# Loading the two weight matrices of an expert under separate waits and semaphores

## The chip, the cores and the metric

One core of one Trainium2 chip runs the program. The metric is the device time of one execution in microseconds, and lower is better. The times of before are 905.05, 907.23 and 911.12 us, with a median of 907.23 us.

## The reference

The program is one decoder layer with the norms after the sublayers, in float32, over 32 sequences of 56 tokens (1792 tokens, width 128). It has three parts: a linear-recurrence attention with 16 heads, a cross-attention over 1500 context rows per sequence, and a block with ordinary attention followed by a mixture of eight experts. Only the mixture is touched by the change. For each token t it computes

```
logits = h @ gate_w + gate_b                     # h: layer norm of x, 128 wide
ew     = softmax over the two largest logits, 0 for the other six experts
hid_e  = relu(h @ W1[e] + b1[e])                 # W1[e]: 128 x 512
out_e  = hid_e @ W2[e] + b2[e]                   # W2[e]: 512 x 128
y      = x + sum over e of ew[t, e] * out_e      # e = 0..7
```

and the layer ends with a layer norm of y plus its input. The kernel computes all eight experts for all tokens and weighs them with ew.

## The kernel before

Every engine has its own program and they meet in semaphores. The mixture runs in 32 turns, numbered n. The 1792 tokens are four chunks of 448 columns, and one turn is one expert e on one chunk c. `turn_of` sets the order: turns 0 to 23 are experts 0 to 5, four chunks each, and turns 24 to 31 alternate between experts 6 and 7 (turn 24 is expert 6 on chunk 0, turn 25 expert 7 on chunk 0, and so on).

Work on an expert's first matrix. It is loaded into `w1r[e % 2]`, so experts e and e-2 share a slot. DVE (`upper(e)`, L1020) masks off its low bits into `w1m`, ACT (`upper_act(e)`, L703) rounds that into `w1h`, POOL (`lower(e)`, L493) writes the difference `w1r - w1m` into `w1l`. ACT and POOL wait for DVE's mask (`m_wm`) and, because `w1h` and `w1l` have two slots too, until PE is through with all hidden layers of expert e-2 (`m_hid`). The second matrix is loaded into `w2r[e % 2]` and used as it is.

PE's part of a turn. `hidden(n)` (L1435) waits for `w1h` and `w1l` of its expert (`m_wh`, `m_wl`) and makes 12 matmuls of 448 columns (L1445), which ACT turns into `hid` with bias and relu (L724). `outputs(n)` (L1449) waits for the expert's weights (`m_w`), for the relus, and from turn 5 on for the weighing of turn n-2 (`m_wt`), and makes 8 matmuls (four calls, L1458) into one PSUM bank. The order on PE in the steady part is hidden(n), outputs(n-1), hidden(n+1), outputs(n), and so on, so that hidden(25), the first of expert 7, stands right behind outputs(23), the last of expert 5, and outputs(25) stands behind hidden(26).

DVE's part. `weigh(n)` (L1153) multiplies the output of turn n by the tokens' weights `ewB` (L1161, `m_wt`) and adds it to `accT` (L1165, `m_acc`). `upper(e)` stands in the same queue: for e = 3 to 6 it comes before weigh(4e-5), and `upper(7)` comes between weigh(21) and weigh(22). ACT has `upper_act(7)` between the relus of turns 23 and 24. POOL has `lower(7)` as its next work after `lower(6)`.

SP's part. SP issues every load of the mixture, in the order of its loop over e = 2 to 7: it waits, loads the two matrices of expert e by `expert(e, u)` (L332 to L334), waits until the weighings of all turns of expert e-2 are done (`m_acc`), and loads the tokens' weights of expert e, 896 KB, into `ewB[e % 2]` (`weights_of_tokens`, L339). The waits ahead of the pair are that the loads of expert e-2 have landed (L348, `m_w`), that `lower(e-2)` is done with `w1r` (L349, `m_wl`), and that the outputs of all turns of expert e-2 are done with `w2r` (L350, `m_out`). Both matrices of a slot count on one semaphore, `m_w[u]`, 16 each, and both `upper` and `outputs` wait for the full 32.

Of the kernel before, what the change touches and what calls it, by code (L numbers as in the profile page):

```python
# [80 lines left out]
def turn_of(n):  # L81

    return (n // CH, n % CH) if n < (NE - 2) * CH else (NE - 2 + n % 2, (n - (NE - 2) * CH) // 2)


def out_bank(n):

    return (5, 6, 7)[n] if n < 3 else 5 + (n + 1) % 2


def build(nc, a, out):

    ctx = ExitStack()
    with ctx:
        def sb(name, shape, dtype=F32):
            return ctx.enter_context(nc.sbuf_tensor(name, shape, dtype))

        def sem(name):
            return ctx.enter_context(nc.semaphore(name))
# [31 lines left out]
        w1r = sb("w1r", [D, 2, FF]); w2r = sb("w2r", [128, 2, FC, D])  # L131
# [112 lines left out]
        c_ht = sem("c_ht"); c_hte = sem("c_hte"); c_xm = sem("c_xm"); c_xh = sem("c_xh"); c_xl = sem("c_xl"); c_gt = sem("c_gt"); c_lg = sem("c_lg"); c_acc = sem("c_acc")  # L244

        m_link = sem("m_link"); m_e = sem("m_e"); m_ew = sem("m_ew"); m_ewt = sem("m_ewt"); m_ewe = sem("m_ewe"); m_b2 = sem("m_b2"); m_ewk = sem("m_ewk"); m_ewb = [sem(f"m_ewb{u}") for u in range(2)]
        m_b1 = sem("m_b1"); m_acc0 = sem("m_acc0"); m_w = [sem(f"m_w{u}") for u in range(2)]; m_hid = sem("m_hid"); m_relu = sem("m_relu")
        m_out = sem("m_out"); m_acc = sem("m_acc"); m_wm = sem("m_wm"); m_wh = sem("m_wh"); m_wl = sem("m_wl");m_wt = sem("m_wt"); f_tr = sem("f_tr"); f_add = sem("f_add")
        f_st = sem("f_st"); f_mv = sem("f_mv"); f_ln = sem("f_ln"); f_rs = sem("f_rs")
        f_y = sem("f_y")  # L250
# [18 lines left out]
        def _(sp):  # L269
# [59 lines left out]
            w1_v = a[F + "W1"]  # L329
            w2_v = a[F + "W2"].rearrange("e (c f) d -> e f c d", f=128)  # L330

            def expert(e, u):  # L332
                sp.dma_start(w1r[:, u, :], w1_v[e]).then_inc(m_w[u], 16)
                sp.dma_start(w2r[:, u], w2_v[e]).then_inc(m_w[u], 16)  # L334

            expert(0, 0)
            expert(1, 1)

            def weights_of_tokens(e):  # L339
                sp.dma_start(ewB[:, e % 2, :], ewk[e].unsqueeze(0).broadcast_to([128, NTOK])).then_inc(m_ewb[e % 2], 16)  # L340
# [4 lines left out]
            weights_of_tokens(0)  # L345
            weights_of_tokens(1)
            for e in range(2, NE):
                sp.wait_ge(m_w[e % 2], 32 * (e // 2))  # L348
                sp.wait_ge(m_wl, e - 1)  # L349
                sp.wait_ge(m_out, CH * (e - 1))  # L350
                expert(e, e % 2)
                sp.wait_ge(m_acc, (e - 1) * CH)
                weights_of_tokens(e)
            oflat = out.rearrange("b n d -> (b n) d").rearrange("(i p) d -> p i d", p=TP)
# [441 lines left out]
        def _(dve):  # L796
# [223 lines left out]
            def upper(e):  # L1020

                u = e % 2
                dve.wait_ge(m_w[u], 32 * (e // 2) + 32)
                if e >= 2:
                    dve.wait_ge(m_wh, e - 1)
                    dve.wait_ge(m_wl, e - 1)
                dve.tensor_scalar(w1m[:, u, :].bitcast(I32), w1r[:, u, :].bitcast(I32), UPPER, None,  # L1027
                                  ALU.bitwise_and).then_inc(m_wm, 1)
# [70 lines left out]
            for e in range(2):  # L1099
                upper(e)  # L1100
# [75 lines left out]
            weigh(0)  # L1176
            weigh(1); weigh(2)
            upper(2)
            weigh(3); weigh(4)
            for n in range(6, NE * CH):  # L1180
                if n % CH == 0 and n < (NE - 2) * CH:
                    upper(n // CH + 1)
                if n == (NE - 2) * CH - 1:
                    upper(NE - 1)
                weigh(n - 1)
                if n > (NE - 2) * CH + 2 and n % 2 == 1:
                    last_sums((n - (NE - 2) * CH) // 2 - 1)
# [9 lines left out]
        def _(pe):  # L1197
# [250 lines left out]

            def outputs(n):  # L1449
                e, c = turn_of(n)  # L1450
                pe.wait_ge(m_w[e % 2], 32 * (e // 2) + 32)
                pe.wait_ge(m_relu, FC * (n + 1))
                if n == 2:
                    pe.wait_ge(m_ewe, CH)
                elif n >= 3:
                    pe.wait_ge(m_wt, n - 2 if n < 5 else n - 1)
                for f in range(FC):
                    mm = pe.matmul(ps[:, out_bank(n), 0:CW], w2r[:, e % 2, f, :], hid[:, n % 2, f, :], start=(f == 0), stop=(f == FC - 1))  # L1458
                mm.then_inc(m_out, 1)
# [136 lines left out]
            pe.wait_ge(c_y, NT)  # L1596
            pe.wait_ge(c_pte, NT)
            outputs(0)
            hidden(2)
            outputs(1)  # L1600
            pe.wait_ge(m_ew, 1)
            spread_pe(0)
            spread_pe(1)
            hidden(3)
            for c in range(2, CH):
                pe.wait_ge(m_ewe, c - 1)
                spread_pe(c)
            outputs(2)
            second_bias_pe(0)
            hidden(4)  # L1610
# [35 lines left out]
```

## Time and profile before

| | |
|---|---|
| median of three runs | 907.23 us |
| the profiled execution | 910.17 us |
| its span, first to last instruction | 908.2 us |
| mean granted clock of TensorE over the span | 0.909 of full speed |
| PE busy with matmuls over the span | 779.3 us (86%) |
| mixture's turns on PE | about 697 to 899 us of the span |

The three runs lie 2.2 us below and 3.9 us above their median. The profiled execution is 2.94 us above that median; 1.97 us of its time lie outside its span. The span is counted from its first instruction, and all times named below are positions in it. A matmul at full clock (2.4 GHz) and one at half clock (1.2 GHz) are told apart by the duration of a group of the same matmuls and by the granted clock of a stretch.

### The profile page before, as it was taken

To read this page: it belongs to the slowest core of one execution; us is meant where nothing else is said; L and a number is where in the kernel's file an instruction comes from. 1 tells how busy PE (TensorE), PEld (TensorE's weight loads), DVE (VectorE), ACT (ScalarE), POOL (GpSimd) and SP (SyncE) were. 2 spreads that over 40 slices of the span, in tenths; PEclk is the share of its full clock that TensorE was granted. 3 is DMA by queue.
4 is the path that set the end of the run, shared out by engine and by line. 5 is a ranking of instruction groups with operands and counts; after the bars stand their busy time and mean duration, and the time that the engine had idled before them with its cause. 6 is when DMAs were issued, how large, how long until landed. Compare 5 with 4: busy or idle time off the path is not lost. (4 is left out here: it accounts for less than half of the span.)

```text
span 908.2 us, 16015 instructions
## 1 busy us (share of the span) xinstructions
PE 779.3 (86%) x6308; PEld 529.1 (58%) x6308; DVE 572.8 (63%) x992; ACT 266.2 (29%) x488; POOL 340.8 (38%) x432
## 2 busy tenths in 40 slices
PE   6979889898998968987989988577677899999796
PEld 3669777655444347964555555355555656776573
DVE  5445988999998965655776774388884322322234
ACT  2900000000000014532443444134444344444241
POOL 7213656666675743830211211434544000000014
PEclk9866999999999998977999999679975899999898
DMA  3000000000000038042878851000000032122101
GB/s 75 1 1 1 1 1 1 0 1 1 0 0 1 0 90 190 23 111 56 193 166 188 192 114 36 1 1 2 2 0 1 1 110 101 64 65 64 64 10 31
DMA packets 27781, 44.48 MB, mean 49 GB/s; under 512 B 12491, under 2 KB 21373, under 8 KB 27715
## 3 DMA queue, kind: packets, MB, share of 16 engines
q1 hardware_dynamic: 27715, 43.56, 19.2%
q8 instruction: 46, 0.75, 0.4%
q14 instruction: 20, 0.16, 0.1%
HBM read 41.66 MB, written 1.89 MB: 48 GB/s over the span
## 5 line engine op out<-in xcount | busy, mean ns | idle before, releaser
L436 POOL TENSOR_TENSOR early<-R 128x128 f32<-128x128 f32 (+6 forms) x112 | 168.8, 1507 | 121.4 <-DVE R L912 116.6
L1269 PE MATMUL ps<-early,head_win 128*128 128x64 f32 (+6 forms) x448 | 136.1, 432 | 13.9 <-DVE R L865 12.9
L1259 PE MATMUL ps<-R,blockones 128*128 128x8 f32 (+54 forms) x440 | 123.7, 408 | 18.1 <-DVE R L841 12.6
L1259 PEld LDWEIGHTS ps<-R,blockones 128*128 128x128 f32 x440 | 78.6, 215 | 59.7 <-DVE R L841 38.7
L1269 PEld LDWEIGHTS ps<-early,head_win 128*128 128x128 f32 x448 | 80.6, 214 | 50.6 <-POOL early L436 18.1
L1458 PE MATMUL ps<-hid,w2r 128*128 128x448 f32 x256 | 102.4, 543 | 1.6 <-DVE qx L1170 0.9
L724 ACT ACTIVATE hid<-ps,b1e 128x448 f32<-128x448 f32 x128 | 76.5, 635 | 85.8 <-PE ps L1445 85.8
L912 DVE TENSOR_TENSOR R<-R 128x16 f32<-128x16 f32 (+54 forms) x110 | 86.8, 790 | 4.0 <-DVE R L906 0.3
L906 DVE TENSOR_TENSOR R<-ps,R 128x16 f32<-128x16 f32 (+54 forms) x110 | 67.7, 615 | 24.1 <-PE ps L1259 23.9
L1458 PEld LDWEIGHTS ps<-hid,w2r 128*128 128x128 f32 x256 | 48.4, 191 | 40.7 <-issue 39.1
L841 DVE TENSOR_TENSOR R<-R 128x16 f32<-128x16 f32 (+54 forms) x110 | 68.7, 625 | 3.8
L615 ACT ACTIVATE R<-R 128x256 f32<-128x256 f32 (+5 forms) x6 | 5.7, 951 | 212.7 <-DVE R L865 212.7
L1369 PE MATMUL ps<-R,qtr 32*56 32x384 f32 x1024 | 60.6, 545 | 4.6 <-DVE R L936 4.2
L1445 PE MATMUL ps<-xh,w1h 128*128 128x448 f32 x128 | 58.9, 460 | 5.4 <-POOL w1l L501 5.4
L1161 DVE TENSOR_TENSOR R<-ps,R 128x448 f32<-128x448 f32 x32 | 19.9, 623 | 68.5 <-PE ps L1458 60.7
L1400 PE MATMUL ps<-R 125*56 125x128 f32 x768 | 52.0, 278 | 12.8 <-ACT R L666 12.8
L501 POOL TENSOR_TENSOR w1l<-w1r,R 128x512 fp32r<-128x512 f32 x8 | 10.2, 1274 | 138.0 <-DVE R L1027 138.0
L936 DVE STREAM_TRANSPOSE R<-R 128x1536 f32<-128x1536 f32 x32 | 56.4, 1767 | 0.1
L1400 PEld LDWEIGHTS ps<-R 125*56 125x56 f32 x768 | 40.3, 129 | 22.6 <-ACT R L666 20.1
L1445 PE MATMUL ps<-xh,w1l 128*128 128x448 f32 x128 | 49.3, 385 | 0.0
L1445 PE MATMUL ps<-xl,w1h 128*128 128x448 f32 x128 | 49.0, 383 | 0.0
L537 POOL TENSOR_TENSOR R<-R,small 120x896 f32<-120x896 f32 x16 | 27.1, 1694 | 52.7 <-DVE small L1094 52.7
(249 smaller groups left out, 1236.0 us busy)
## 6 DMA issues: line engine op xcount, KB each, us to landing
R<-in_ctx SPq DMA_DIRECT2D x16, 1344.0 KB
R<-ewk SPq DMA_DIRECT2D x8, 896.0 KB, 4.4
qtr<-qkeep SPq DMA_DIRECT2D x64, 56.0 KB, 3.9
R<-in_ctx SPq DMA_DIRECT2D x16, 156.0 KB
w1r<-in_L_ffn_W SPq DMA_DIRECT2D x8, 256.0 KB, 2.7
w2r<-in_L_ffn_W SPq DMA_DIRECT2D x8, 256.0 KB, 3.2
res<-in_x SPq DMA_DIRECT2D x1, 896.0 KB, 6.5
qkeep<-qx SPq DMA_DIRECT2D x8, 112.0 KB, 2.2
```

The costliest lines, as they stand in the source:

```text
L436: nc.gpsimd.tensor_tensor(o, K[:, bs, 0:W], Q[:, bs, t:t + 1].broadcast_to([128, HB, W]), ALU.mult).then_inc(s_Tq, 1)
L724: nc.scalar.activation(hid[:, n % 2, f, :], ps[:, 1 + f, 0:CW], ACT.Relu, bias=b1e[:, e % 2, f:f + 1]).then_inc(m_relu, 1)
L841: dve.tensor_tensor(Tw[:, half, 0:HB * t].rearrange("p (b j) -> p b j", j=t), K[:, bs, 0:t], Wv[:, bs, t:t + 1].broadcast_to([128, HB, t]) ...
L906: dve.tensor_tensor(x.rearrange("p (c b j) -> p c b j", c=2, j=t), ps[:, 2 * half:2 * half + 2, 0:GB * t].rearrange("p c (b j) -> p c b j" ...
L912: dve.tensor_tensor(K[:, bs, 0:t], K[:, bs, 0:t], x.rearrange("p (b j) -> p b j", j=t), ALU.subtract).then_inc(s_K, 1)
L936: dve.transpose(cT[:, i % 2, b].rearrange("p c k n -> p (c k n)"), ctxr[:, i % SLOTS, b, :]).then_inc(b_tr, 1)
L1259: mm = pe.matmul(ps[:, 2 * half + c, 0:GB * t], blockones[:, :], Tw[:, half, c * GB * t:(c + 1) * GB * t], start=True, stop=True)
L1269: mm = pe.matmul(ps[:, 4 + 2 * half + c, 0:GB * W], head_win[:, (7 - t % T8) * H:(15 - t % T8) * H], Tq[:, half, t % 2, c * GB * W:(c + 1) ...
L1369: pe.matmul(ps[64 * b:64 * b + NS, g, 0:SW], qtr[rs, w, k, b * NS:(b + 1) * NS], cT[rs, w, b, :, k, :], start=(k == 0), stop=(k == 3 and g ...
L1400: mm = pe.matmul(ps[64 * b:64 * b + NS, 7, 0:D], pxT[0:CR, j % 2, c * QP + 64 * b:c * QP + 64 * b + NS], ctxr[0:CR, j % SLOTS, b, c * D:(c ...
L1445: mm = pe.matmul(ps[:, 1 + f, 0:CW], w[:, e % 2, f * 128:(f + 1) * 128], x[:, c * CW:(c + 1) * CW], start=(part == 0), stop=(part == 2))
L1458: mm = pe.matmul(ps[:, out_bank(n), 0:CW], w2r[:, e % 2, f, :], hid[:, n % 2, f, :], start=(f == 0), stop=(f == FC - 1))
```

## The change

The pair function `expert` becomes two functions, `first_matrix` and `second_matrix`. The second matrix gets a semaphore pair of its own, `m_wo`. In SP's loop the first matrix is issued behind the wait on `m_wl` alone, the second behind the wait on `m_out` as before; the wait on the landing of expert e-2's loads is taken out. `upper` waits for the first matrix alone, `outputs` for the second alone. The order of everything else in SP's queue stays. The loads of experts 0 and 1 stay in their order.

```diff
+        m_wo = [sem(f"m_wo{u}") for u in range(2)]
...
-            def expert(e, u):
-                sp.dma_start(w1r[:, u, :], w1_v[e]).then_inc(m_w[u], 16)
-                sp.dma_start(w2r[:, u], w2_v[e]).then_inc(m_w[u], 16)
-
-            expert(0, 0)
-            expert(1, 1)
+            def first_matrix(e):
+                sp.dma_start(w1r[:, e % 2, :], w1_v[e]).then_inc(m_w[e % 2], 16)
+
+            def second_matrix(e):
+                sp.dma_start(w2r[:, e % 2], w2_v[e]).then_inc(m_wo[e % 2], 16)
+
+            for e in range(2):
+                first_matrix(e)
+                second_matrix(e)
...
             for e in range(2, NE):
-                sp.wait_ge(m_w[e % 2], 32 * (e // 2))
                 sp.wait_ge(m_wl, e - 1)
+                first_matrix(e)
                 sp.wait_ge(m_out, CH * (e - 1))
-                expert(e, e % 2)
+                second_matrix(e)
                 sp.wait_ge(m_acc, (e - 1) * CH)
                 weights_of_tokens(e)
...
             def upper(e):
                 u = e % 2
-                dve.wait_ge(m_w[u], 32 * (e // 2) + 32)
+                dve.wait_ge(m_w[u], 16 * (e // 2) + 16)
...
             def outputs(n):
                 e, c = turn_of(n)
-                pe.wait_ge(m_w[e % 2], 32 * (e // 2) + 32)
+                pe.wait_ge(m_wo[e % 2], 16 * (e // 2) + 16)
```

## Rows read from the trace of the kernel before

**Rows 1.** The page: busy time of the engines over the span; the granted clock by slice.
```profile
PE 779.3 (86%) x6308; PEld 529.1 (58%) x6308; DVE 572.8 (63%) x992; ACT 266.2 (29%) x488; POOL 340.8 (38%) x432
PEclk9866999999999998977999999679975899999898
```

**Rows 2.** Waits, 690 to 909 us: who waited for whom, total us, times, longest us.
```profile
DVE R L1027 <- DMA w2r<-in_L_ffn_W: 44.1, 5, 13.1
...
PE ps L1445 <- POOL w1l L501: 5.4, 1, 5.4
```

**Rows 3.** The chain that ended last, 720 to 909 us: start us, us, what.
```profile
839.46 3.01 PE ps L1458 x8
842.47 2.43 PE ps L1445 x12
844.89 3.02 PE ps L1458 x8
...
847.99 0.33 SPq L333
...
848.36 3.10 DMA w2r<-in_L_ffn_W
...
851.48 0.44 DVE R L1027
...
851.98 1.28 POOL w1l L501
...
853.31 4.85 PE ps L1445 x12
858.15 3.48 PE ps L1458 x8
861.64 2.42 PE ps L1445 x12
```

**Rows 4.** Stretches: window, us, busy of PE, PEld, DVE, ACT, POOL, clock, DMA, GB/s.
```profile
752.00:841.00 89.00, 89.00 (x328) 61.60 (x327) 23.90 (x36) 42.29 (x75) 5.10 (x4) 1.00 0.21 65
...
848.00:853.30 5.30, 0.00 (x0) 0.00 (x0) 1.79 (x3) 1.36 (x3) 1.27 (x1) 0.89 0.32 99
853.30:861.10 7.80, 7.79 (x20) 5.75 (x21) 1.68 (x3) 3.91 (x7) 0.00 (x0) 0.64 0.33 120
861.10:895.00 33.90, 33.90 (x131) 23.55 (x130) 10.99 (x30) 14.28 (x24) 9.00 (x12) 1.00 0.06 14
```

**Rows 5.** Order of time on SP's queue: start us, us, what was issued.
```profile
831.99 0.33 SPq L340 DMA_DIRECT2D R<-ewk  x1
...
848.36 0.43 SPq L334 DMA_DIRECT2D w2r<-in_L_ffn_W  x1
855.15 0.33 SPq L340 DMA_DIRECT2D R<-ewk  x1
```

**Rows 6.** Order of time on DVE: start us, us, what, idle before and its releaser.
```profile
830.69 1.27 DVE L1165 TENSOR_TENSOR R<-R 128x448 f32<-128x448 f32 x1
...
837.73 0.62 DVE L1165 TENSOR_TENSOR R<-R 128x448 f32<-128x448 f32 x1
851.48 0.43 DVE L1027 TENSOR_SCALAR R<-w1r 128x512 int32<-128x512 int32 x1 [13.12 <-DMA w2r<-in_L_ffn_W]
```

**Rows 7.** Order of time on ACT (L709, L715).
```profile
840.22 0.19 ACT L709 COPY b1e<-prep 128x4 f32<-128x4 f32 x1
851.94 0.62 ACT L715 CAST w1h<-R 128x512 fp32r<-128x512 f32 x1 [11.53 <-DVE R L1027]
```

**Rows 8.** Order of time on POOL (L501).
```profile
808.79 1.28 POOL L501 TENSOR_TENSOR w1l<-w1r,R 128x512 fp32r<-128x512 f32 x1 [20.74 <-DVE R L1027]
```

**Rows 9.** Loads of w1r, from issue to landing.
```profile
DMA to landing us min/median/max: 2.6/2.7/3.6
```

**Rows 10.** Loads of w2r, from issue to landing.
```profile
DMA to landing us min/median/max: 3.0/3.2/3.9
```

**Rows 11.** Loads of the tokens' weights (ewk), from issue to landing.
```profile
DMA to landing us min/median/max: 4.2/4.4/6.3
```

More of the change, by code:

```diff
@@ L246, in build @@
         m_link = sem("m_link"); m_e = sem("m_e"); m_ew = sem("m_ew"); m_ewt = sem("m_ewt"); m_ewe = sem("m_ewe"); m_b2 = sem("m_b2"); m_ewk = sem("m_ewk"); m_ewb = [sem(f"m_ewb{u}") for u in range(2)]
-        m_b1 = sem("m_b1"); m_acc0 = sem("m_acc0"); m_w = [sem(f"m_w{u}") for u in range(2)]; m_hid = sem("m_hid"); m_relu = sem("m_relu")
+        m_b1 = sem("m_b1"); m_acc0 = sem("m_acc0"); m_w = [sem(f"m_w{u}") for u in range(2)]; m_wo = [sem(f"m_wo{u}") for u in range(2)]; m_hid = sem("m_hid"); m_relu = sem("m_relu")
         m_out = sem("m_out"); m_acc = sem("m_acc"); m_wm = sem("m_wm"); m_wh = sem("m_wh"); m_wl = sem("m_wl");m_wt = sem("m_wt"); f_tr = sem("f_tr"); f_add = sem("f_add")
```

## The prediction

> **What bounds the kernel now.** I read the page first: PE is busy for 86% of the span, and the granted clock dips in several slices, one of them late [rows 1]. The change touches only the experts' loads, so the question is where PE waits for something that descends from such a load. The list of waits of the mixture answers it [rows 2]. DVE's masking (L1027) waits five times for a pair of loads, 44.1 us in all, but PE's hidden matmuls (L1445) wait for what comes of it only once, 5.4 us. So four of these five waits are paid by engines with time to spare, and one by PE as well. The chain of waits shows which [rows 3]: PE runs without a gap up to 847.91 (844.89 + 3.02, the outputs of turn 23), then the chain leaves PE, goes through SP's issue of the pair of expert 7, the landing of its second matrix, the mask on DVE and the difference on POOL, and comes back to PE at 853.31 with hidden(25), the first turn of expert 7. The stretches show what follows [rows 4]: the mean granted clock is 1.00 from 752 to 841, 0.89 in the pause, 0.64 from 853.3 to 861.1 and 1.00 again behind that. After the pause PE is at the lower level (1.2 GHz) for a while.
>
> Why this pair alone is exposed: SP issues expert e's pair when expert e-2's last outputs are done. For e = 2 to 6 the first use is several turns away, but the last two experts alternate, so hidden(25) stands directly behind the outputs that the pair waited for.
>
> **The change part by part.**
>
> *The first matrix of expert 7 moves forward.* It now needs only that POOL's difference of expert 5 is done, which in before ended at 810.07 [rows 8], and that SP gets to it. SP's queue ahead of it holds the wait for the weighing of turn 19 and the load of the tokens' weights of expert 6. In before that load went out at 831.99 [rows 5], held by the weighing that ended at 830.69 + 1.27 [rows 6], which was itself behind a mask that waited for its pair. So 832.3 (831.99 + 0.33) is the latest issue of the first matrix, 15.7 us ahead of the 847.99 of before [rows 3]. It may come some 4 us earlier, as that mask no longer waits; I don't need that.
>
> *Does it arrive in time?* It stands behind 896 KB of tokens' weights on the same queue. No row shows the two one behind the other, so I bound it. From below: it lands as if alone, 2.6 us [rows 9], at 834.9. From above: it waits for the slowest landing of the tokens' weights, 6.3 us [rows 11], and then takes the slowest of its own, 3.6 us, 842.2 in all. I take the medians one after the other, 4.4 + 2.7, so 839.4.
>
> *The three steps behind it.* DVE comes to the mask of expert 7 when weighing 21 ends, 837.73 + 0.62 = 838.35 [rows 6]. ACT and POOL must also wait until hidden(23) is done, 839.46, where the outputs of turn 22 begin [rows 3]; ACT's bias copy ends at 840.41 [rows 7]. With the landing at 839.4, mask (0.44), difference (1.28) and the gaps of about 0.1 give about 841.2; ACT's 0.62 is beside POOL's. From the latest landing, 842.2, the two are ready at 844.0. PE needs them at 847.91. So both bounds leave at least 3.9 us and the pause of 5.4 us goes: **-5.4 us**.
>
> *The slow matmuls after it.* Twelve hidden matmuls took 4.85 us instead of 2.43, and the eight of the outputs 3.48 instead of 3.01 [rows 3]: 2.42 + 0.47 = **-2.9 us** if the clock stays up. It was at 1.00 through 89 us in which PE was busy all the time [rows 4], and with the pause gone nothing here interrupts PE. Checked as a whole: hidden(24) began at 842.47 and hidden(26) at 861.64, 19.17 us apart; a turn is 844.89 - 839.46 = 5.43, two are 10.87. The difference is **8.3 us**.
>
> Here a rule can be weighed. The row shows one execution, in which the twelve hidden matmuls and part of the outputs ran at the lower level. The Trainium skill (TensorE: Matmul & The Clock Gate, "What's actually happening") says the number of slow matmuls at a warm-up varies from run to run of the same kernel. By the row the sum is 8.3; by the rule it is 5.4 and something that differs between executions. The row is one execution, so it neither shows nor denies that.
>
> *The second matrix of expert 7 stays where it was*, behind outputs(23), at about 848.0, no longer behind the first. Its user comes sooner: hidden(25), outputs(24) and hidden(26) now run from 847.91 for 2.43 + 3.01 + 2.43, so outputs(25) begins at 855.78 instead of 864.06. With 3.0 to 3.9 us [rows 10] it lands by 851.9. Cover of 3.9 us, cost nothing; without cover PE would pause there.
>
> *The tokens' weights of expert 7* went out at 855.15 [rows 5], held by a weighing that stood behind the late mask. That weighing now ends 1.3 us after outputs(23), at 849.2. The load lands 4.2 to 6.3 us later [rows 11], by 855.5; weighing 25 wants it when outputs(25) ends, 858.8. Cost nothing.
>
> *The other experts.* The masks of experts 3 to 6 lose their waits on DVE [rows 2], and ACT and POOL go earlier with them. PE waited for none of them, so 0. The wait taken out of SP's queue was for loads that had landed long before: 0. The two added semaphores and the split waits add a few instructions on SP beside waits of many microseconds; from below 0, from above one issue of 0.33 [rows 3] in each of six rounds, all off PE's path: 0. The loads of experts 0 and 1 don't change order: 0.
>
> *The tail* behind the last outputs hangs on PE alone and moves forward with it.
>
> **Sum.** -5.4 - 2.9 = -8.3 us, from 910.17 to 901.9 in the profiled execution. That execution is 2.94 us above the median of the runs; taking the same 8.3 off 907.23 gives **898.9**, 0.91% less.
>
> **Rivals.**
>
> *A. The pause goes, but a usual execution of before lost less to the clock than this one.* For it: in the pause the mean clock is 0.89 [rows 4], so if it fell once, the lower level held for about 1.2 of its 5.3 us (2 x 0.11 x 5.3); the fall came close before PE resumed, and an execution in which it came that much later would lose only the 5.4. Against: the one trace at hand has it. Time: 907.23 - 5.4 = 901.8. It is the skill's rule above, taken as a mechanism of this kernel.
>
> *B. The second matrix or the tokens' weights become the late load.* They are now needed 8.3 us sooner. If both crowd one queue and the second matrix is delayed by a whole load of the tokens' weights, 3.9 + 6.3 = 10.2 us, it lands at 858.2: PE pauses 2.4 us, with up to 2.9 more for the clock. Time 901.3 to 904.2. Against: it is issued first.
>
> *C. The change doesn't do what it says:* the first matrix is still late, because something ahead of it on SP holds it until outputs(23). The code order and 831.99 [rows 5] speak against it; it needs a landing after 846.1 (847.91 - 1.8). Time about 907.
>
> *D. Slower: PE's clock.* The pause of before divides PE's busy run. If the chip cuts the clock in the longer unbroken run, each turn at 1.2 GHz costs the doubled time of its matmuls, up to 5.43 us more. It decides from the second turn on (8.3 / 5.43 = 1.5): four such turns give 898.9 + 21.7 = 920.6. Against: 1.00 held over 89 us without a pause and over 33.9 us later [rows 4].
>
> **How the numbers follow.** Forecast 0.62, A 0.22, B 0.06, C 0.06, D 0.04. The runs of before spread from 2.2 below to 3.9 above their median. The low end is 898.9 less 2.2 and about 1 for a larger clock loss, 895.5; the high end is A's 901.8 with most of that upward spread, 905. C and D are left out, and a little of each tail. A measurement of this kernel can tell about 1%, which is 9.1 us; the forecast is 0.8 short of that, so it falls beyond in some four of ten of its own cases (0.25), in a few of A's (0.02), and otherwise within. Faster 0.28, within 1% 0.68, slower 0.04.
>
> **What would show it.** In the changed trace the wait of L1445 for POOL's `w1l` is gone, L1458 of turn 23 and L1445 of turn 25 touch, and the clock is 1.00 from 752 to 895. SP issues w1r of expert 7 between 827 and 833, right behind the tokens' weights, and w2r near 848. L1027 of expert 7 runs within 838 to 843 and no longer waits for w2r. Wrong would be: PE waiting at L1458 for w2r (B), w1r of expert 7 issued near 848 (C), or a clock below 1.00 between 752 and 895 without a pause (D).

## The result, and the profile after

The changed kernel takes 899.57 us (median of 12 runs, 897.13 to 905.87) against 909.79 us for the kernel before (12 runs beside it, 905.05 to 912.28). The ratio is 0.9903 with a 95% interval of 0.9878 to 0.9929, so 0.7 to 1.2% faster. The prediction was 898.9 us with a gain of 8.3 us; 0.97% of 909.79 is 8.8 us.

The profiled execution has a span of 895.3 us, 12.9 less than that of before, which is more than the change brought. To take the difference apart I use a mark that every profile has: the first matmul with the second bias (`second_bias_pe`), which stands between outputs(2) and hidden(4). None of the moved loads has landed by then: the first of them is issued at 724.37 here, 0.15 us ahead of the mark, and lands 6.2 us later. The mark starts at 729.16 in the profile of before and at 724.52 here, so 4.6 us of the 12.9 come from earlier work that both kernels share. From the mark to the end of the span before takes 179.04 us and after 170.78, **8.26 us** less.

In the lines below PE is TensorE with its matmuls, PEld its loading of weights, DVE VectorE, ACT ScalarE, POOL GpSimd, and SP the engine that issues the loads. Line numbers after the change are three higher than before: L1448 is hidden, L1461 outputs, L1030 the mask, L504 POOL's difference. The chain of waits of the changed kernel, start us, us, what, from hidden(24) on:

```profile
837.81 2.43 PE ps L1448 x12
840.24 3.01 PE ps L1461 x8
843.25 2.43 PE ps L1448 x12
845.67 3.01 PE ps L1461 x8
848.68 2.43 PE ps L1448 x12
851.11 3.01 PE ps L1461 x8
```

This answers to [rows 3]. The chain no longer leaves PE: hidden(25) begins at 843.25, where outputs(23) end, and takes 2.43 us. From hidden(24) to hidden(26) it is now 848.68 - 837.81 = 10.87 us instead of 19.17.

The same piece as stretches (window, us, busy of PE, PEld, DVE, ACT, POOL, clock, DMA, GB/s), for [rows 4]:

```profile
747.90:843.30 95.40, 95.40 (x350) 65.62 (x350) 22.95 (x40) 44.22 (x80) 6.40 (x5) 1.00 0.19 61
843.30:848.70 5.40, 5.40 (x21) 3.75 (x20) 1.23 (x2) 2.38 (x4) 0.00 (x0) 1.00 0.60 211
848.70:882.10 33.40, 33.40 (x129) 23.24 (x129) 11.00 (x30) 14.28 (x24) 8.99 (x12) 1.00 0.06 16
```

The granted clock is 1.00 (2.4 GHz) from end to end. What SP issued, for [rows 5]:

```profile
822.86 0.33 SPq L343 DMA_DIRECT2D R<-ewk  x1
823.23 0.43 SPq L333 DMA_DIRECT2D w1r<-in_L_ffn_W  x1
843.28 0.38 SPq L336 DMA_DIRECT2D w2r<-in_L_ffn_W  x1
844.59 0.33 SPq L343 DMA_DIRECT2D R<-ewk  x1
```

Expert 7's first matrix leaves right behind the tokens' weights of expert 6, 20 us ahead of hidden(25); the second leaves as outputs(23) end. Landing of the first matrices, then of the second ones, for [rows 9, 10]:

```profile
DMA to landing us min/median/max: 4.2/5.1/6.2
```
```profile
DMA to landing us min/median/max: 2.6/2.8/4.4
```

The first matrices land later after their issue than before (5.1 us in the median instead of 2.7), and that costs nothing. They stand behind other loads now: expert 7's landed 6.2 us after its issue, 0.6 us behind the tokens' weights issued 0.4 us ahead of it, while the same load with none just ahead of it took 2.6 us in the run with the late first matrix below. DVE, ACT and POOL for expert 7, for [rows 6 to 8]:

```profile
833.62 0.42 DVE L1030 TENSOR_SCALAR R<-w1r 128x512 int32<-128x512 int32 x1
```
```profile
835.66 0.61 ACT L718 CAST w1h<-R 128x512 fp32r<-128x512 f32 x1
```
```profile
834.95 1.27 POOL L504 TENSOR_TENSOR w1l<-w1r,R 128x512 fp32r<-128x512 f32 x1 [15.86 <-PE ps L1448]
```

The mask runs as soon as weighing 21 is through, and POOL's releaser is PE's hidden(23) instead of the mask: the wait for the load is gone from this piece. Both copies are ready by 836.3, 7 us before PE wants them.

The positions that the prediction named as signs are those of the trace before. Moved by the 4.64 us by which this execution is ahead at the mark, the first matrix of expert 7 goes out at 827.87, its mask runs at 838.26 and the second matrix goes out at 847.92, all as named.

### The profile page after: what moved, and what is told of

Read it like the earlier page. It is cut to its first block and busy times, and to the rows that moved or that the text cites. A ratio compares the mean times of both kernels' runs of the same rounds, so it can differ in the third digit from the quotient of the medians.

```text
span 895.3 us, 16009 instructions
## 1 busy us (share of the span) xinstructions
PE 767.9 (86%) x6308; PEld 519.4 (58%) x6308; DVE 569.7 (64%) x992; ACT 265.5 (30%) x488; POOL 340.6 (38%) x432
## 5 line engine op out<-in xcount | busy, mean ns | idle before, releaser
L1272 PE MATMUL ps<-early,head_win 128*128 128x64 f32 (+6 forms) x448 | 134.6, 427 | 13.9 <-DVE R L868 12.9
L1262 PE MATMUL ps<-R,blockones 128*128 128x8 f32 (+54 forms) x440 | 121.6, 402 | 18.8 <-DVE R L844 13.3
L1262 PEld LDWEIGHTS ps<-R,blockones 128*128 128x128 f32 x440 | 76.5, 210 | 60.6 <-DVE R L844 39.9
L1272 PEld LDWEIGHTS ps<-early,head_win 128*128 128x128 f32 x448 | 78.5, 208 | 51.1 <-POOL early L439 18.2
L1461 PE MATMUL ps<-hid,w2r 128*128 128x448 f32 x256 | 103.5, 548 | 1.6 <-DVE qx L1173 0.9
L1461 PEld LDWEIGHTS ps<-hid,w2r 128*128 128x128 f32 x256 | 48.7, 192 | 41.3 <-issue 39.8
L504 POOL TENSOR_TENSOR w1l<-w1r,R 128x512 fp32r<-128x512 f32 x8 | 10.2, 1276 | 126.2 <-DVE R L1030 110.4
L1448 PE MATMUL ps<-xh,w1h 128*128 128x448 f32 x128 | 57.5, 449 | 0.0
L1448 PE MATMUL ps<-xh,w1l 128*128 128x448 f32 x128 | 47.7, 373 | 0.0
L1448 PE MATMUL ps<-xl,w1h 128*128 128x448 f32 x128 | 47.3, 370 | 0.0
```

Of the source, the lines that this page charges most:

```text
L1262: mm = pe.matmul(ps[:, 2 * half + c, 0:GB * t], blockones[:, :], Tw[:, half, c * GB * t:(c + 1) * GB * t], start=True, stop=True)
L1272: mm = pe.matmul(ps[:, 4 + 2 * half + c, 0:GB * W], head_win[:, (7 - t % T8) * H:(15 - t % T8) * H], Tq[:, half, t % 2, c * GB * W:(c + 1) ...
L1448: mm = pe.matmul(ps[:, 1 + f, 0:CW], w[:, e % 2, f * 128:(f + 1) * 128], x[:, c * CW:(c + 1) * CW], start=(part == 0), stop=(part == 2))
```

## The experiments

One theory stood against four rivals. **T1**, that of the prediction: PE's one pause ahead of hidden(25), with the clock loss behind it, is the whole gain. By clock loss I mean the time that the matmuls right behind a pause take beyond their usual 2.43 and 3.01 us. **Rivals**: that the masks no longer standing on DVE for experts 3 to 6 bring something (T2), that the clock dip has another cause or is unusual (T3), that the split semaphores and not the time of issue do it (T4), that the first matrix needs more of its lead than the prediction's limit says (T5). All medians are of runs beside runs of the kernel before on the same chip, whose medians there were 909.1 and 909.2 us; a ratio is not the quotient of two medians.

**Expert 7 alone.**
```diff
                 sp.wait_ge(m_wl, e - 1)
+                if e < NE - 1:
+                    sp.wait_ge(m_out, CH * (e - 1))
                 first_matrix(e)
                 sp.wait_ge(m_out, CH * (e - 1))
```


> The changed kernel, but only expert 7's first matrix goes out early; those of experts 2 to 6 wait for the outputs of expert e-2 as in the kernel before. Theory T1 (PE's one pause ahead of hidden(25) is the whole gain): same time as the changed kernel, 8.3 us under the kernel before (ratio 0.991), hidden(25) directly behind outputs(23). Rival T2 (masks that no longer stand on DVE for experts 3 to 6 also bring something): only part of the gain, ratio 0.993 or more.

Measured: 900.62 us, ratio 0.9897 (0.9862 to 0.9932). From the mark to the end 170.82 us, as in the changed kernel (170.78). Here DVE's mask of expert 6 waits for its load again (hidden is L1450, outputs L1463, the mask L1032):

```profile
831.83 0.43 DVE L1032 TENSOR_SCALAR R<-w1r 128x512 int32<-128x512 int32 x1 [6.95 <-DMA w1r<-in_L_ffn_W]
...
841.10 0.42 DVE L1032 TENSOR_SCALAR R<-w1r 128x512 int32<-128x512 int32 x1
```

The second of these lines is the mask of expert 7, which waits for nothing. PE does not notice either; outputs(23) and hidden(25) touch:

```profile
847.72 3.01 PE ps L1463 x8
850.72 2.43 PE ps L1450 x12
```

One moved load of six carries everything; T2 is out.

**All but expert 7.**
```diff
                 sp.wait_ge(m_wl, e - 1)
+                if e == NE - 1:
+                    sp.wait_ge(m_out, CH * (e - 1))
                 first_matrix(e)
```


> The reverse: the first matrices of experts 2 to 6 go out early, that of expert 7 waits for the outputs of turn 23 as before; the semaphores are split. T1: the pause is there again. The mask waits for the first matrix alone, so it lands 2.7 instead of 3.1 + 0.4 us after the first issue and the pause is about 4.6 instead of 5.4 us; gain 0.8 us (ratio 0.999), clock loss behind the pause still about 2.9. T2: several us of gain, ratio 0.997 or less.

Measured: 907.22 us, ratio 0.9977 (0.9953 to 1.0001). The chain (start us, us, what; the mask is L1032, POOL's difference L506):

```profile
844.21 3.02 PE ps L1463 x8
...
847.30 2.72 DMA w1r<-in_L_ffn_W
...
850.04 0.44 DVE R L1032
...
850.54 1.28 POOL w1l L506
...
851.87 4.85 PE ps L1450 x12
856.71 3.37 PE ps L1463 x8
```

The pause is back at 4.6 us (847.23 to 851.87) with the slow matmuls behind it. From the mark to the end it is 178.22 us, 0.8 less than before, as expected: the mask waits for the first matrix instead of the second, and the second is issued 0.4 us later and takes 0.4 longer. The times alone would not exclude the 0.997 of T2; the pause in the trace and the run before this one do.

**Split semaphores only.**
```diff
                 sp.wait_ge(m_wl, e - 1)
-                first_matrix(e)
                 sp.wait_ge(m_out, CH * (e - 1))
+                first_matrix(e)
                 second_matrix(e)
```


> The changed semaphores and waits of the users (mask for the first matrix, outputs for the second), but both matrices of every expert are issued behind the outputs of expert e-2 as before. T1 (the moment of issue is what counts): the pause shrinks from 5.4 to about 4.6 us, clock loss stays, 0.8 us under the kernel before (ratio 0.999). Rival T4 (it is the landing of the second matrix that the mask waited for): most of the 8.3 us, ratio 0.992.

Measured: 907.20 us, ratio 0.9994 (0.9960 to 1.0028); T4 is out. From the mark to the end it is 177.12 us, 1.9 less than before and not the 0.8 expected. The pause was 4.7 us, as expected. The clock loss was not (hidden is L1448, outputs L1461; chain, then the stretches of the pause and behind it):

```profile
847.42 3.02 PE ps L1461 x8
...
855.16 4.00 PE ps L1448 x12
859.16 3.01 PE ps L1461 x8
```
```profile
850.40:855.10 4.70, 0.02 (x1) 0.00 (x0) 1.73 (x3) 1.31 (x3) 1.26 (x1) 0.95 0.39 112
855.10:862.10 7.00, 6.94 (x21) 5.06 (x22) 1.74 (x3) 3.94 (x7) 0.01 (x1) 0.79 0.40 133
```

The twelve matmuls behind the pause took 4.00 us, so 1.6 over 2.43, and the outputs nothing more; I had expected 2.9. The pause repeats to 0.1 us between the two runs that shortened it, the clock loss does not.

**The pause filled.** The kernel before, its loads unchanged, with 24 matmuls in PE's pause whose result nothing uses:
```diff
             for n in range(5, NE * CH):
+                if n == (NE - 2) * CH + 1:
+                    for k in range(24):
+                        pe.matmul(ps[:, 7, 0:CW], w1h[:, 0, 0:128], xh[:, 0:CW], start=True, stop=True)
                 hidden(n)
```


> The kernel before with 24 extra matmuls of 448 columns (24 x 0.2025 = 4.9 us at full clock) into an unused bank, on PE between outputs(23) and hidden(25); their result isn't used, the loads stay as before. T1 says two terms, 5.4 for the pause and 2.9 for the clock behind it: hidden(25) starts when the difference of expert 7 is ready, as before, but its 12 matmuls take 2.43 instead of 4.85 us and the outputs behind it 3.01 instead of 3.48, so 2.9 us under the kernel before (ratio 0.997), 5.4 over the changed one. Rival T3 (the clock dip has another cause than the pause, or usual runs don't have it): as the kernel before, ratio 1.000.

Measured: 906.44 us, ratio 0.9973 (0.9944 to 1.0002); from the mark to the end 176.50 us, 2.5 less than before. The chain (lines as in the kernel before):

```profile
841.33 3.02 PE ps L1458 x8
...
844.79 3.17 DMA w2r<-in_L_ffn_W
...
849.83 2.70 PE ps L1445 x12
852.52 3.01 PE ps L1458 x8
```

The stretches of the same kernel, up to hidden(25) and behind its start:

```profile
844.40:849.80 5.40, 4.79 (x24) 4.11 (x22) 1.78 (x3) 1.35 (x3) 1.28 (x1) 1.00 0.33 97
849.80:855.50 5.70, 5.67 (x21) 4.01 (x22) 1.70 (x3) 3.47 (x7) 0.00 (x0) 1.00 0.46 161
```

hidden(25) still starts 5.5 us late (849.83 instead of 844.35), but PE is idle for 0.6 us of that only, the clock stays at 1.00 (2.4 GHz) and the slow matmuls are gone. With PE kept busy the dip is gone, so PE's being idle was its cause, and the first half of T3 is out; whether the dip is usual, the next runs show. The twelve matmuls behind the 0.6 us took 2.70 us, 0.27 over 2.43 at a clock of 1.00: that much of what I count as clock loss is the price of starting again and not of the clock. It is most of why 2.5 us came back and not 2.9. The timed ratio agrees with the expected 0.997, but its interval reaches 1.0002, so the times alone do not show a gain of this size.

**The kernel before, twice more,** for its profile and with no edit.

> The kernel before, once more, for its profile. T1: the pause of 5.4 us ahead of hidden(25) is the same; if the clock loss is a fixed consequence it is 2.9 us again, if it varies between executions (rival A of the prediction) it lies between 0 and about 3.

> As before_again_1: a third profile of the kernel before. Pause 5.4 us; clock loss 2.9 us if fixed, anything from 0 to about 3 if it varies.

Measured: one time each, 912.91 and 907.23 us. The chain of the first, then of the second:

```profile
847.66 3.02 PE ps L1458 x8
...
856.05 4.85 PE ps L1445 x12
860.89 3.44 PE ps L1458 x8
```
```profile
842.49 3.02 PE ps L1458 x8
...
851.03 4.76 PE ps L1445 x12
855.78 3.01 PE ps L1458 x8
858.79 2.44 PE ps L1445 x12
```

The pause of the second and what follows it, as stretches:

```profile
845.50:851.00 5.50, 0.00 (x0) 0.00 (x0) 1.77 (x3) 1.34 (x3) 1.27 (x1) 0.79 0.32 95
851.00:858.80 7.80, 7.77 (x21) 5.85 (x22) 1.70 (x3) 3.93 (x7) 0.00 (x0) 0.71 0.30 120
```

The pauses are 5.4 and 5.5 us; the clock loss is 2.42 + 0.43 = 2.85 us in the first and 2.33 in the second. With the 2.9 of [rows 3] and the 2.8 and 1.6 of the two experiments that kept a pause, the loss was there in five profiles of five, between 1.6 and 2.9 us; some 0.27 of it would be the new start, if that costs here what it cost behind the filled pause. That settles the other half of T3. The moment of the fall to 1.2 GHz moves: reckoned as in rival A, from the mean clock in the pause (0.79 here, 0.89 in [rows 4], 0.95 with split semaphores), it lay 0.5 to 2.3 us ahead of PE's next matmul. What sets it stays open.

**The first matrix of expert 7 late, but one turn ahead of before.**
```diff
                 sp.wait_ge(m_wl, e - 1)
+                if e == NE - 1:
+                    sp.wait_ge(m_out, CH * (e - 1) - 1)
                 first_matrix(e)
```


> The changed kernel, but expert 7's first matrix is issued behind the outputs of turn 22, one turn (5.43 us) ahead of where the kernel before issued it. T1 with the prediction's limit (landing 1.8 us ahead of hidden(25) is enough): it lands 2.7 us after the end of outputs(22), 2.7 us ahead of the end of outputs(23), so POOL's difference is ready about 0.9 us before PE needs it: no pause, time as the changed kernel (0.991). Rival T5 (the early issue needs more of the lead that the change gives, for instance because DVE is then busy weighing): a pause of 1 us or more and the clock loss, ratio 0.993 or more.

Measured: 901.58 us, ratio 0.9909 (0.9880 to 0.9937); mark to end 170.74 us, as the changed kernel. SP's issue, the mask, POOL's difference, and on PE outputs(23) with hidden(25):

```profile
841.95 0.33 SPq L333 DMA_DIRECT2D w1r<-in_L_ffn_W  x1
```
```profile
844.55 0.43 DVE L1032 TENSOR_SCALAR R<-w1r 128x512 int32<-128x512 int32 x1 [6.79 <-DMA w1r<-in_L_ffn_W]
```
```profile
845.05 1.29 POOL L506 TENSOR_TENSOR w1l<-w1r,R 128x512 fp32r<-128x512 f32 x1 [21.90 <-DVE R L1032]
```
```profile
844.29 3.01 PE ps L1463 x8
847.30 2.43 PE ps L1450 x12
```

The difference is ready at 846.34, and hidden(25) began at 847.30 without a pause: 0.96 us to spare where 0.9 was expected. So the 20 us of lead in the changed kernel are far more than needed; one turn earlier is enough, and T5 is out.

**The second matrix of expert 7 behind its tokens' weights.**
```diff
                 sp.wait_ge(m_out, CH * (e - 1))
-                second_matrix(e)
+                if e < NE - 1:
+                    second_matrix(e)
                 sp.wait_ge(m_acc, (e - 1) * CH)
                 weights_of_tokens(e)
+                if e == NE - 1:
+                    second_matrix(e)
```


> The changed kernel, but expert 7's second matrix goes out behind its tokens' weights, so behind 896 KB on the same queue. Tests the cover of 3.9 to 4.7 us that the prediction gave the second matrix. Tokens' weights issue 1.35 us after outputs(23) and land 5.5 us later by the changed kernel's median; the second matrix, if it lands 2.8 us behind them, comes 9.6 us after outputs(23), and outputs(25) wants it 7.9 us after: a pause of about 1.7 us ahead of outputs(25), 1.7 us over the changed kernel (ratio 0.993). If the two loads overlap fully, it lands in time and the ratio is 0.991.

Measured: 901.99 us, ratio 0.9931 (0.9901 to 0.9961); mark to end 171.74 us, 1.0 over the changed kernel. The chain (outputs are L1464) and the wait:

```profile
842.29 3.02 PE ps L1464 x8
...
846.69 0.33 SPq L343
...
847.06 6.77 DMA w2r<-in_L_ffn_W
...
853.87 3.27 PE ps L1464 x8
```
```profile
PE ps L1464 <- DMA w2r<-in_L_ffn_W: 0.7, 1, 0.7
```

A pause of 0.7 us ahead of outputs(25), not 1.7: the second matrix landed 6.77 us after its issue, not 8 us or so. The tokens' weights ahead of it landed 6.3 us after their own issue, at 853.0, and it only 0.8 us behind them, at 853.8, where I had added its 2.8 us in full. The outputs behind the pause took 3.27 us, 0.26 more than usual at a clock of 1.00 (2.4 GHz): a new start, as with the filled pause, and no fall of the clock. The cover that the prediction gave this load is real, and a load behind 896 KB uses it up. The ratio alone does not tell this run from the changed kernel's 0.9903.

## Why the prediction was right

*Which wait is exposed.* Right. The list of waits named one pause of PE, and moving one load took the whole of it (8.22 us from mark to end with expert 7 alone, 8.26 with all).

*-5.4 us for the pause.* Right. The copies were ready 7 us before PE, within the bounds worked out (3.9 us or more to spare). The landing behind the tokens' weights, taken as 7.1 us after issue by adding two medians, was 6.2; nothing hung on it. The 1.8 us from landing to readiness, used as the limit, held to 0.1 us in the run with the late first matrix.

*-2.9 us for the slow matmuls.* Right in this trace and as a mechanism, since filling the pause kept the clock up. About 0.27 of it, by the filled pause, is a new start and not the clock; the prediction did not tell the two apart, and both go with the pause. As a term it is 1.6 to 2.9 us in five profiles, 2.3 to 2.9 in the three of before, so 2.9 was the top of what was seen.

*Rival A* (0.22) said that usual executions lose nothing to the clock and the gain is 5.4 us, a ratio of 0.994. The interval ends at 0.9929 and three profiles of before show a loss of 2.3 to 2.9 us, so it fell as stated. Its mechanism is there in part: the fall of the clock does come at different moments, but in none of the five profiles so late that nothing was lost. The Trainium skill (TensorE: Matmul & The Clock Gate, "What's actually happening") says that the number of slow matmuls at a kernel's start varies from run to run of the same kernel. Behind a pause in mid-kernel these runs agree: over three executions of the kernel before the loss differed by 0.6 us, and it was never zero.

*Rival B* did not occur: the second matrix landed in time. Made to occur, with the tokens' weights ahead, it cost 1.0 us and not the 2.4 to 5.3 that I had priced by adding two landings; the two loads land 0.8 us apart. *Rival C* fell with SP's rows. *Rival D* fell with the clock at 1.00 through 134 us of unbroken matmuls.

*The edits priced at 0.* Right as far as the runs can tell: the split semaphores alone, in a run that also lacks the wait taken out of SP's queue, are within 0.1% of before, with an interval of 0.4% below to 0.3% above; their 1.9 us from mark to end are a pause 0.7 us and a clock loss 1.3 us smaller. The earlier masks of experts 3 to 6 bring nothing from mark to end beyond 0.8 us that belongs to expert 7's own pair.

*The absolute time.* 898.9 against 899.57. The base was the median of three runs, 907.23; with 12 runs it is 909.79. The gain by the medians is thus 10.2 us and by the ratio 8.8, while the profiles' 8.3 lies inside the interval. That the time came out within 0.7 us is partly luck: the base was 2.6 us low and the gain by the medians 1.9 us above the forecast, and the two nearly cancel. So is the agreement of 8.26 with 8.3 to the second digit: against the other two profiles of before the stretch behind the mark is 8.30 and 7.86 us shorter.

## What to carry to other kernels

When a pair of loads waits for the release of two buffers, look for which of the two is released first and which has the longer path to its use: here only the first matrix had three engines of work behind it, and its buffer had been free for 38 us (810.07 to 847.99). Of many waits that a trace lists on a loading path, the one that counts is where the order of the work breaks its own rhythm, here the two experts that alternate at the end; count a pause of PE at more than its length. Behind all five pauses of 4.6 us or more the matmuls were slow and cost another 1.6 to 2.9 us; behind the one of 0.7 us the clock stayed at 1.00 and the new start cost 0.26.

## What was not expected of the hardware

The start of the mark wandered between 724.52 and 731.98 us over the ten profiles, with no order by kernel, while the stretch from the mark to the end repeated to 0.1 us among the three kernels whose PE is not interrupted (170.74, 170.78, 170.82). In these profiles the spread of the whole times is thus mostly made ahead of the mark; the granted clock of 600 to 690 us alone was between 0.82 and 0.90. What sets it there was not tried. Without a pause of PE, a difference of 1 us in a late stage can be read from one such profile when it is counted from a common mark, and not from ten or twelve whole times, whose interval is some 5 us wide. With the pause the same kernel still gave 178.64 to 179.08 us.
